# Splitting the last unit's products of a two-pass matrix kernel into column halves

## The edit

The last unit's twelve products of 512 columns become 24 of 256. The first column halves go on gathering in the block's own bank; the second halves of this unit gather in another bank (`ps_acc[:, 2]`), from zero. The first half's products all come first; when they are done VectorE adds x to the first half, and adds x to the earlier part of the second half into `part_sums`. TensorE transposes the first half between the second half's third and fourth pair of high products. When the second half's products are done, VectorE adds them to `part_sums`. Each half now has its own statistics, square root, reciprocal, normalization and store: ScalarE normalizes the first half, which needs the shift, and VectorE the second.

```diff
--- before.py
+++ after.py
...
@@ -163,6 +169,14 @@
 
             return ps_acc[:, 1].rearrange("p (m c) -> p m c", c=C)
 
+        def second_bank():
+
+            return ps_acc[:, 2, :HALF]
+
+        def late_tiles(h):
+
+            return slice(h * T // 2, (h + 1) * T // 2)
+
         def last_unit(b):
 
             return HEAD - 1 if b < WIDE else (b + 1) * PER_BLOCK - 1
...
@@ -194,12 +208,12 @@
 
             def store_half(h):
 
-                g, part = BLOCKS - 1, slice(h * T // 2, (h + 1) * T // 2)
+                g = BLOCKS - 1
                 if h == 0:
+                    sp.wait_ge(late_normed, 1)
+                else:
                     sp.wait_ge(normed, g + 1)
-                else:
-                    sp.wait_ge(late_normed, 1)
-                sp.dma_start(out[g][:, h * HALF:(h + 1) * HALF], rows[:, g % 2, part].rearrange("p m c -> p (m c)"))\
+                sp.dma_start(out[g][:, h * HALF:(h + 1) * HALF], rows[:, g % 2, late_tiles(h)].rearrange("p m c -> p (m c)"))\
                     .then_inc(stored[g % 2], 16)
 
             load_x(0)
...
@@ -266,14 +280,22 @@
                     act.wait_ge(rstd_ready, g)
                 nc.scalar.activation(std[:], mean_var[:, :, 1], ACT.Sqrt, bias=eps_col[:]).then_inc(std_ready, 1)
 
-            def norm_late():
-
-                late, g = late_bank(), BLOCKS - 1
+            def take_late_std(h):
+
+                act.wait_ge(late_means, h + 1)
+                if h == 0:
+                    act.wait_ge(rstd_ready, BLOCKS - 1)
+                nc.scalar.activation(std[:, late_tiles(h)], mean_var[:, late_tiles(h), 1], ACT.Sqrt, bias=eps_col[:])\
+                    .then_inc(late_std, 1)
+
+            def norm_first_half():
+
+                g = BLOCKS - 1
                 act.wait_ge(shift_ready, 1)
                 act.wait_ge(stored[g % 2], 16 * (g // 2))
-                for m in range(T // 2, T):
-                    r = nc.scalar.activation(rows[:, g % 2, m], late[:, m], ACT.Identity,
-                                             scale=rstd[:, m:m + 1], bias=shift[:, m - T // 2:m - T // 2 + 1])
+                for m in range(T // 2):
+                    r = nc.scalar.activation(rows[:, g % 2, m], ps_turn[:, m], ACT.Identity,
+                                             scale=rstd[:, m:m + 1], bias=shift[:, m:m + 1])
                 r.then_inc(late_normed, 1)
 
             round_x(0)
...
@@ -294,8 +316,9 @@
                     act.wait_ge(evals_loaded, 16)
                     act.wait_ge(neg_t_ready, 1)
                     nc.scalar.activation(coef[:], coef[:], ACT.Exp, scale=neg_t[:]).then_inc(coef_ready, 1)
-            take_std(BLOCKS - 1)
-            norm_late()
+            take_late_std(0)
+            norm_first_half()
+            take_late_std(1)
 
         @block.gpsimd
         def _(pool):
...
@@ -341,15 +364,22 @@
                 nc.vector.tensor_tensor(sums[:, b % 2], ps_acc[:, bank(b)], x_raw[:, g * W:(g + 1) * W], ALU.add)\
                     .then_inc(added, 1)
 
-            def add_x_half(h):
+            def add_first_half():
+
+                b, at = 2 * BLOCKS - 1, (BLOCKS - 1) * W
+                dve.wait_ge(half_used, 1)
+                dve.wait_ge(turned, b - 1)
+                nc.vector.tensor_tensor(sums[:, b % 2, :HALF], ps_acc[:, bank(b), :HALF], x_raw[:, at:at + HALF], ALU.add)\
+                    .then_inc(added, 1)
+                nc.vector.tensor_tensor(part_sums[:], ps_acc[:, bank(b), HALF:], x_raw[:, at + HALF:at + W], ALU.add)\
+                    .then_inc(part_added, 1)
+
+            def add_second_half():
 
                 b = 2 * BLOCKS - 1
-                if h == 0:
-                    dve.wait_ge(lo_used, UNITS)
-                    dve.wait_ge(turned, b - 1)
-                part, at = slice(h * HALF, (h + 1) * HALF), (BLOCKS - 1) * W + h * HALF
-                nc.vector.tensor_tensor(sums[:, b % 2, part], ps_acc[:, bank(b), part], x_raw[:, at:at + HALF], ALU.add)\
-                    .then_inc(added, 1)
+                dve.wait_ge(half_used, 2)
+                dve.wait_ge(part_added, 1)
+                nc.vector.tensor_tensor(sums[:, b % 2, HALF:], second_bank(), part_sums[:], ALU.add).then_inc(added, 1)
 
             def stats(src, m):
 
...
@@ -395,25 +425,40 @@
                     r = norm(g, ps_turn[:, m], m)
                 r.then_inc(normed, 1)
 
+            def late_stats(h, src):
+
+                for m in range(h * T // 2, (h + 1) * T // 2):
+                    s = stats(src[:, m], m)
+                s.then_inc(stats_ready, 1)
+                dve.wait_ge(stats_ready, BLOCKS + h)
+                for m in range(h * T // 2, (h + 1) * T // 2):
+                    s = nc.vector.bn_aggr(mean_var[:, m, :], stat6[:, m, :])
+                s.then_inc(late_means, 1)
+
+            def take_late_rstd(h):
+
+                dve.wait_ge(late_std, h + 1)
+                nc.vector.reciprocal(rstd[:, late_tiles(h)], std[:, late_tiles(h)]).then_inc(late_rstd, 1)
+                dve.wait_ge(late_rstd, h + 1)
+
             def last_rows():
 
-                late = late_bank()
-                g, src = BLOCKS - 1, lambda m: ps_turn[:, m] if m < T // 2 else late[:, m]
+                late, g = late_bank(), BLOCKS - 1
+                add_first_half()
                 dve.wait_ge(turned, 2 * BLOCKS)
                 dve.wait_ge(mean_ready, g)
-                for m in range(T // 2):
-                    stats(src(m), m)
+                dve.wait_ge(normed, g)
+                late_stats(0, ps_turn)
+                add_second_half()
+                take_late_rstd(0)
+                nc.vector.scalar_tensor_tensor(out=shift[:], in0=mean_var[:, :T // 2, 0], scalar=-1.0,
+                                               in1=rstd[:, :T // 2], op0=ALU.mult, op1=ALU.mult).then_inc(shift_ready, 1)
                 dve.wait_ge(late_turned, 1)
+                late_stats(1, late)
+                take_late_rstd(1)
+                dve.wait_ge(stored[g % 2], 16 * (g // 2))
                 for m in range(T // 2, T):
-                    s = stats(src(m), m)
-                s.then_inc(stats_ready, 1)
-                row_means(g)
-                take_rstd(g)
-                dve.wait_ge(stored[g % 2], 16 * (g // 2))
-                nc.vector.scalar_tensor_tensor(out=shift[:], in0=mean_var[:, T // 2:T, 0], scalar=-1.0,
-                                               in1=rstd[:, T // 2:T], op0=ALU.mult, op1=ALU.mult).then_inc(shift_ready, 1)
-                for m in range(T // 2):
-                    r = norm(g, src(m), m)
+                    r = norm(g, late[:, m], m)
                 r.then_inc(normed, 1)
 
             nc.vector.memset(dark[:], 0.0).then_inc(dark_ready, 1)
...
@@ -438,8 +483,6 @@
                     if b >= BLOCKS:
                         norm_rows(b - BLOCKS)
                 low_unit(u)
-            add_x_half(0)
-            add_x_half(1)
             last_rows()
 
         @block.tensor
...
@@ -458,18 +501,42 @@
                     last = nc.tensor.transpose(ps_turn[:, m], sums[:, b % 2, m * P:(m + 1) * P], ident[:])
                 last.then_inc(turned, 1)
 
-            def last_turn():
-
-                b, late = 2 * BLOCKS - 1, late_bank()
-                pe.wait_ge(added, BLOCKS)
-                pe.wait_ge(normed, BLOCKS - 1)
-                for m in range(T // 2):
-                    last = nc.tensor.transpose(ps_turn[:, m], sums[:, b % 2, m * P:(m + 1) * P], ident[:])
-                last.then_inc(turned, 1)
-                pe.wait_ge(added, BLOCKS + 1)
-                for m in range(T // 2, T):
-                    last = nc.tensor.transpose(late[:, m], sums[:, b % 2, m * P:(m + 1) * P], ident[:])
-                last.then_inc(late_turned, 1)
+            def half_products(acc, side, part, i, h, start, stop):
+
+                u, k = UNITS - 1, TILES - T + i
+                at = i * W + h * HALF
+                return nc.tensor.matmul(acc, side[:, k * C:(k + 1) * C], part[:, u % SPLIT, at:at + HALF],
+                                        start=start, stop=stop, skip_group_check=h == 0)
+
+            def turn_half(h, into):
+
+                b = 2 * BLOCKS - 1
+                pe.wait_ge(added, BLOCKS + h)
+                for m in range(h * T // 2, (h + 1) * T // 2):
+                    last = nc.tensor.transpose(into[:, m], sums[:, b % 2, m * P:(m + 1) * P], ident[:])
+                return last
+
+            def last_products():
+
+                u, first, second = UNITS - 1, ps_acc[:, bank(2 * BLOCKS - 1), :HALF], second_bank()
+                pe.wait_ge(hi_ready, made(u))
+                for i in range(T):
+                    half_products(first, y_hi, a_hi, i, 0, False, False)
+                    half_products(first, y_lo, a_hi, i, 0, False, False)
+                pe.wait_ge(lo_ready, made(u))
+                for i in range(T):
```

(24 more changed lines are left out.)

## The computation

```python
def reference(x, adj, evals, t):          # x 4096x128, adj 4096x4096, float32
    x_spec = jnp.einsum('nk,nc->kc', adj, x)
    coefs = jnp.exp(-evals * jnp.clip(t[0], 1e-8, None))[:, None]
    out = jnp.einsum('nk,kc->nc', adj, coefs * x_spec)
    return layernorm(x + out, axis=-1)    # (v - mean) / sqrt(var + 1e-5) over 128 channels
```

## Where the time went without the edit

| what | value |
|---|---|
| median of 3 runs | 374.09 us |
| the profiled execution's own time | 373.44 us |
| its span, first to last instruction | 371.7 us |
| TensorE (PE) busy | 362.5 us, 98% |
| VectorE (DVE) busy | 330.8 us, 89% |
| ScalarE (ACT) busy | 271.0 us, 73% |
| chain that ended last: PE, DMA, SyncE's queue, DVE, ACT | 87%, 7%, 2%, 1%, 1% |
| granted TensorE clock, mean | 0.995 of full speed |

### Profiler output for the unedited kernel

One profiled execution on the slowest core, in us unless ns is written; L12 is line 12 of the kernel. 1 busy time (PEld: TensorE's weight loads), 2 busy tenths in 40 slices (PEclk: granted clock), 3 DMA queues, 4 the chain that ended last, 5 costly groups with the idle time before them and its releaser, 6 DMA issues.

```text
span 371.7 us, 4356 instructions
## 1 busy us (share of the span) xinstructions
PE 362.5 (98%) x1616; PEld 297.4 (80%) x1616; DVE 330.8 (89%) x316; ACT 271.0 (73%) x222; POOL 0.7 (0%) x6
## 2 busy tenths in 40 slices
PE   8899999999999999999999999999999999999993
PEld 6687788878888888888888888888888888888882
DVE  4898889899889987999989998999999899998973
ACT  4887778787688767889977777767767767667641
POOL 0000000000000000000000000000000000000000
PEclk9999999999999999999999999999999999999997
DMA  7999999999999999999999999999999999999700
GB/s 251 415 410 410 423 421 407 425 421 421 419 423 419 421 421 421 413 380 427 420 420 403 416 351 397 402 331 428 353 419 413 362 423 361 424 345 397 314 2 28
DMA packets 23637, 140.82 MB, mean 379 GB/s; under 512 B 2880, under 2 KB 3392, under 8 KB 8768
## 3 DMA queue, kind: packets, MB, share of 16 engines
q1 hardware_dynamic: 23616, 140.54, 94.2%
HBM read 138.43 MB, written 2.10 MB: 378 GB/s over the span
## 4 chain that ended last, share of the span: by engine, by line
PE 87%; DMA 7%; SPq 2%; DVE 1%; ACT 1%; issue 1%; ACTq 0%
PE ps_acc L479 28%; PE ps_acc L490 28%; PE ps_acc L482 28%; DMA raw<-in_a_wide 7%; PE ps_turn L458 2%; SPq L213 2%; DVE a_lo L319 1%; ACT a_hi L241 1%; SPq L183 0%; DVE stat L356 0%; DVE x_lo L311 0%; ACT rows L275 0%; PE ps_turn L467 0%; DVE sums L351 0%; ACTq L39 0%
## 5 line engine op out<-in xcount | busy, mean ns | idle before, releaser
L319 DVE TENSOR_TENSOR a_lo<-raw,a_hi 128x2048 fp32r<-128x2048 f32 (+2 forms) x162 | 293.7, 1839 | 29.5 <-ACT a_hi L241 27.5
L241 ACT ACTIVATE a_hi<-raw 128x2048 fp32r<-128x2048 f32 (+2 forms) x162 | 250.2, 1559 | 72.0 <-PE ps_acc L482 42.2
L479 PE MATMUL ps_acc<-a_hi,x_hi 128*128 128x512 f32 x256 | 101.3, 396 | 2.5 <-ACT a_hi L241 2.4
L479 PE MATMUL ps_acc<-a_hi,y_hi 128*128 128x512 f32 x256 | 100.4, 392 | 0.0
L482 PE MATMUL ps_acc<-a_hi,x_lo 128*128 128x512 f32 x256 | 100.1, 391 | 0.0
L482 PE MATMUL ps_acc<-a_hi,y_lo 128*128 128x512 f32 x256 | 99.7, 389 | 0.0
L490 PE MATMUL ps_acc<-a_lo,x_hi 128*128 128x512 f32 x256 | 69.1, 390 | 0.0
L490 PE MATMUL ps_acc<-a_lo,y_hi 128*128 128x512 f32 x256 | 68.5, 389 | 0.0
L479 PEld LDWEIGHTS ps_acc<-a_hi,x_hi 128*128 128x128 f32 x256 | 48.2, 188 | 15.0 <-issue 3.2
L490 PEld LDWEIGHTS ps_acc<-a_lo,x_hi 128*128 128x128 f32 x256 | 47.8, 188 | 10.7 <-DVE a_lo L319 0.7
L490 PEld LDWEIGHTS ps_acc<-a_lo,y_hi 128*128 128x128 f32 x256 | 48.1, 188 | 10.1
(11 more groups left out here) (27 smaller groups left out, 35.5 us busy)
## 6 DMA issues: line engine op xcount, KB each, us to landing
raw<-in_a_rows SPq DMA_DIRECT2D x64, 1024.0 KB, 8.7
raw<-in_a_wide SPq DMA_DIRECT2D x36, 1024.0 KB, 12.1
raw<-in_a_cols SPq DMA_DIRECT2D x16, 1024.0 KB, 10.1
raw<-in_a_wide SPq DMA_DIRECT2D x22, 512.0 KB, 12.4
x_raw<-in_x_turned SPq DMA_DIRECT2D x4, 512.0 KB, 10.4
out<-rows SPq DMA_DIRECT2D x7, 256.0 KB, 8.3
raw<-in_a_wide SPq DMA_DIRECT2D x4, 256.0 KB, 3.6
x_raw<-in_x SPq DMA_DIRECT2D x2, 512.0 KB, 12.7
```

Of the source, the lines that this page charges most:

```text
L241: nc.scalar.activation(a_hi[:, u % SPLIT, span(u, h)], raw[:, u % RAW, span(u, h)], ACT.Copy)\
L319: nc.vector.tensor_tensor(a_lo[:, u % SPLIT, span(u, h)], raw[:, u % RAW, span(u, h)], a_hi[:, u % SPLIT, span(u, h)].bitcast(F32), ALU.su ...
L479: nc.tensor.matmul(acc, side_hi[:, tile], part, start=k == 0, stop=False)
```

## On the chip

The edit hardly moved the run time (-0.18%).

The changed kernel takes 373.18 us in the median of 22 runs (372.67 to 374.45), the kernel before, run beside it, 373.99 us (373.38 to 374.55). The ratio is 0.9982 with a 95% interval from 0.9975 to 0.9988: faster by 0.67 us, between 0.45 and 0.93. (The two medians alone lie 0.81 apart; the ratio and its interval are what the text goes by.) That is clear of no change; whether it is over 0.2% the interval leaves open.

A forecast was written before the change was run, and what follows sets the result against it. TensorE was taken to bound the kernel until its last product, followed by 6.4 us of serial epilogue. Minus 1.05 plus 0.25 gave 0.8 us, less 0.1 for hand-overs 0.7, so 373.4 us, range 372.7 to 374.3.

The forecast's parts named there:

- the divided chances: Whole kernel: faster by over 0.2% got 0.46, within 0.2% got 0.40, slower got 0.14.
- what had been held back: Whole sum: 0.1 us taken off the 0.8 us gain for the hand-overs, giving 0.7 us.
- The last product ends about 0.2 us later: TensorE, last unit: half products at 0.115 us cost nothing extra, two transposes add 0.22 us.
- The wait of the transposes is nearly hidden by six half products: TensorE, last unit: six half products (0.69 us) cover the first addition of 0.42 us and its hand-over.
- The second addition starts 0.05 late, behind the first half's statistics: VectorE, epilogue: queueing behind the first half's statistics makes the second addition add about 0.05 us.
- Half of the addition, two aggregations less, no shift, VectorE's normalization for ScalarE's: Behind the last product: addition 0.75 to 0.40, aggregations minus 0.19, shift and hand-over minus 0.2, normalizations 0.72 for 0.81.
- Statistics, square root, reciprocal and transfer stay: Epilogue behind the last product: these remaining steps were claimed to stay as before.
- The last store doesn't queue: End of the kernel: the last store no longer queues behind the other, issued at 369.01; minus 0.2 us.
- The way to slower: TensorE, last unit: weight loads not overlapped, 24 products at 0.19 take 4.6 us, not 2.7; about 375.2 us; slower: 0.14.
- the five savings behind the last product: Epilogue: addition minus 0.35, aggregations 0.19, shift 0.2, normalization 0.1, last store's queueing 0.2; summed as minus 1.05 us.

## Review

### Why the prediction was nearly right

**The main cause of the gain.** The first half is finished beside the second half's products, so behind the last product only half of the epilogue is left, and the last store finds its queue free. Behind the last product's end the kernel before needs 6.38 us and the changed one 5.22, 1.16 less: the last rows are ready 0.80 sooner (3.86 to 3.06 us behind that product), and the last issue ends 0.36 us behind them instead of 0.65; the remaining 0.07 is within the rounding of the spans. The split makes the last product end 0.43 us later. What is left, 0.73 us, is the difference between the two closing stretches, from the last unit's first product to the end of the span (9.28 and 8.55 us), and the runs show 0.67 us (ratio 0.9982, 0.9975 to 0.9988).

**It takes both parts.** The four experiments, with the two kernels (us, all counted from the last unit's first product):

| kernel | last rows ready | last issue ends | end of the span |
|---|---|---|---|
| before | 6.76 | 7.41 | 9.28 |
| separate chains alone, order of the change | 7.43 | 7.79 | 9.64 |
| separate chains alone, both halves' statistics first | 6.67 | 7.31 | 9.12 |
| split products alone, epilogue of before | 6.81 | 7.45 | 9.27 |
| changed, first store held until both halves are ready | 6.39 | 7.31 | 9.10 |
| changed | 6.39 | 6.75 | 8.55 |

With the split products alone the last issue ends 0.04 us later than before; adding the separate chains and their early store to the split makes it end 0.70 us sooner. Of that, 0.42 is that the last rows are ready sooner (6.81 to 6.39), and 0.28 is the last store's issue, which ends 0.36 us behind its rows in place of 0.64. Without the split, separate chains make the rows ready only 0.09 us sooner. A free queue alone isn't the cause either: with the chains alone in the change's order the issue also ended 0.36 us behind its rows, but these were ready 0.67 us later than before, since the second half's statistics stood behind the whole first chain. Holding the first store until both halves are ready costs 0.56 us of the gain, more than the 0.28 above, since then the second issue starts only 0.45 us behind the first, 0.54 us after its rows are ready.

**What was forecast.** 373.4 us, 0.7 below the 374.09 of before, from 372.7 to 374.3; measured 373.18, beside 373.99 of before. The size and the direction hold, and a gain that straddles 0.2% is what the divided chances said. That the size fits so closely is in part luck: the last product was delayed by 0.23 us more than forecast, and what had been held back, with small gains that weren't forecast, made up for it. Step by step:

- *The last product ends about 0.2 us later.* It ended 0.43 later (3.33 us after the unit's first product in place of 2.90). I had taken 0.115 us for a product of 256 columns, half of one of 512, and so no cost of the split itself; they follow each other every 0.12 us, 24 of them in 2.87 us instead of 12 in 2.72, which costs 0.15. The two transposes cost 0.30 instead of 0.22: the product behind them came 0.22 late, and its follower another 0.08. The trace doesn't name the cause of the 0.08, but it could have been read before: in the kernel before, too, the second product behind a block's transposes comes 0.31 us after the first in place of 0.23.
- *The wait of the transposes is nearly hidden by six half products.* Right: the addition ended at 364.80, just as TensorE came to them, and they started at 364.96, at most 0.06 us late by the spacing of the products; that is within the 0.30 above.
- *The second addition starts 0.05 late, behind the first half's statistics.* It didn't: it started 0.03 us after the last product's end, as before.
- *Half of the addition, two aggregations less, no shift, VectorE's normalization for ScalarE's: minus 0.35, 0.19, 0.2 and 0.1.* Measured minus 0.32, 0.13, 0.20 and 0.08. An aggregation alone is 0.095 us in the row of four, but the pair still took 0.25.
- *Statistics, square root, reciprocal and transfer stay.* Nearly: the statistics end 0.06 us sooner, square root and reciprocal 0.01, and the end of the span behind the last issue went from 1.87 to 1.80, which is within the rounding.
- *The last store doesn't queue: minus 0.2.* Measured minus 0.29, from the rows being ready to the end of the issue (0.65 to 0.36 us). Beside the wait of 0.22 us the queued issue itself was longer, 0.43 us in place of 0.33.
- *The way to slower: a weight load of 0.19 us that no longer hides under a short product.* It didn't come: the load still lasts 0.19 us, and the next starts 0.12 us after it, so loads overlap each other and the products.

So the five savings behind the last product were forecast as 1.05 and measured 1.02; with 0.07 from the statistics and the square root and 0.07 from the rounded last step the sum there is 1.16. What delays the last product's end was forecast as 0.2 and is 0.43. The 0.23 lost there meets 0.11 more behind the last product, 0.05 for the second addition that wasn't delayed, and the 0.1 that was held back for hand-overs.

The Trainium skill, page "TensorE: Matmul & The Clock Gate", section "Back-to-back issue gap", gives the isolated gap at full clock as the columns divided by 2.4 GHz plus 2.5 ns, so about 216 ns for 512 columns and 109 for 256. This trace has 0.227 and 0.12 us, some 0.01 above it for either width. A cost per product, and not one per column, is what makes two halves dearer than a whole, and the trace bears that out with 2.87 us against 2.72. For a sustained stream of loads and products the same section gives about 131 ns at 512 columns; the trace doesn't agree, and its 0.227 us decides.

The page "DMA: Bandwidth & Descriptors" of the Trainium skill, section "Anatomy of one DMA — SWDGE (gpsimd) path", puts most of the roughly 2 us of fixed time in a transfer down to the receipt of the last write at its target. It says so of transfers issued from GpSimd, these come from SyncE, and no run here takes that time apart; what the trace shows is that from the end of the last issue to the end of the span the kernels need 1.80 to 1.87 us for 128 KB, which the change hardly moves.

### What to carry to other kernels

Count the closing stretch from the last big product, and ask of each step behind it whether half of it could be done while the other half is still being made. Here splitting paid only when both the making and the finishing were split; each alone gave 0.16 us at best, both gave 0.73. When the last results go out in pieces, look at when each piece is ready: with two stores ready 0.2 us apart the last issue ended 0.3 us later behind its rows than with a free queue, with both held until the same moment 0.56 us later, and with the issues 1.1 or 1.4 us apart it ended as soon as with a free queue.

### What the runs showed of the hardware

TensorE's granted clock had a dip between 9 and 18 us in some executions, long before the changed part. The windows of 0 to 9 and 9 to 18 us, first of the kernel before, then of the changed one (after the two bounds: length, then busy us of each engine with its count, the granted clock, the DMA share and GB/s):

```profile
0.00:9.00 9.00, 7.44 (x28) 5.85 (x28) 3.74 (x8) 4.64 (x7) 0.70 (x6) 1.00 0.75 246
9.00:18.00 9.00, 7.46 (x32) 5.89 (x33) 7.32 (x6) 7.38 (x7) 0.00 (x0) 1.00 1.03 415
```

```profile
0.00:9.00 9.00, 6.96 (x28) 5.40 (x28) 3.40 (x8) 4.64 (x7) 0.70 (x6) 1.00 0.75 231
9.00:18.00 9.00, 7.28 (x25) 5.88 (x26) 7.48 (x7) 7.19 (x7) 0.00 (x0) 0.81 1.02 414
```

A mean of 0.81 is a mix of the two levels, 2.4 GHz for most of the stretch and 1.2 for the rest: between 12 and 14 us the changed kernel's granted clock is 0.50. Ahead of the dip TensorE had waited more in the first 9 us: it was busy for 6.96 us there, against 7.44. No run tests whether that is the cause of the dip. Of the six profiled executions four had the dip, and their last units began at 362.75 to 363.36 us; the two without it, one of the kernel before and one of the changed kernel with its stores held back, began at 362.42 and 362.30. The kernels do the same work up to there, and the last unit of the changed kernel began at 362.75 with the dip and at 362.30 without it when only its stores were moved. So the head of an execution moves the end by up to 1 us, more than the change under study is worth. That is why the experiments are read by their closing stretches, which agree with the expectations to 0.07 us in three of four, and not by their spans.
